# Attention over a graph: ten instead of eight of the sixteen blocks of probabilities are turned by transfers

**Profile.** How to read it: one execution, slowest core, us unless ns; L and a number is a source line. 1 busy time by engine, 2 the same in 40 slices (tenths; PEclk the granted TensorE clock), 3 DMA queues, 4 the chain that set the end, 5 groups by cost and what they waited for, 6 DMA issues and landing times. The chain is left out here.

```text
span 3400.0 us, 83228 instructions
## 1 busy us (share of the span) xinstructions
PE 3326.3 (98%) x30242; PEld 2071.7 (61%) x30242; DVE 2778.1 (82%) x5033; ACT 2759.1 (81%) x4998; POOL 2284.3 (67%) x2296
## 2 busy tenths in 40 slices
PE   6999999999999999999999999999999999999996
PEld 3565666656666565666656666566665656656564
DVE  6778888787887878878788887878878788787877
ACT  5887878879788887878878788787887878788784
POOL 6448667585775857758586675866758577585764
PEclk9999999999999999999999999999999999999999
DMA  5566666766667766677766667666576665766654
GB/s 177 101 130 146 125 138 126 133 147 130 139 120 133 150 130 143 116 134 149 130 146 120 133 136 134 142 134 137 120 133 150 135 142 113 133 149 131 146 106 92
DMA packets 1324677, 452.93 MB, mean 133 GB/s; under 512 B 1239920, under 2 KB 1272688, under 8 KB 1324272
## 3 DMA queue, kind: packets, MB, share of 16 engines
q1 hardware_dynamic: 1324272, 447.62, 65.0%
HBM read 109.84 MB, written 37.75 MB: 43 GB/s over the span
## 5 line engine op out<-in xcount | busy, mean ns | idle before, releaser
L617 DVE CUSTOM_DVE_ANT_0 ps_s<-ps_s,mask,score_scale 128x1024 f32<-128x1024 f32 x1024 | 1278.1, 1290 | 316.0 <-PE ps_s L445 311.8
L1009 POOL TENSOR_TENSOR p_half<-probs_even,p_half 128x1024 f16<-128x1024 f32 x256 | 546.1, 2133 | 526.6 <-ACT p_half L870 526.5
L858 ACT ACTIVATE pt<-ps_t 128x512 f16<-128x512 f32 x1024 | 555.6, 594 | 386.1 <-PE ps_t L456 381.8
L1009 POOL TENSOR_TENSOR p_half<-w_stage,p_half 128x1024 f16<-128x1024 f32 x256 | 547.9, 2140 | 469.1 <-ACT p_half L870 414.0
L474 PE MATMUL ps_o<-pt,v 128*64 128x256 f16 x12288 | 768.3, 275 | 3.4 <-DVE v L657 2.0
L474 PEld LDWEIGHTS ps_o<-pt,v 128*64 128x64 f16 x12288 | 631.2, 110 | 191.0 <-issue 122.3
L608 DVE SCALAR_TENSOR_TENSOR pt<-ps_t,pt 128x512 f16<-128x512 f32 x1024 | 656.8, 683 | 0.5 <-ACT pt L858 0.5
L492 PE MATMUL ps_f<-ht,w_hi 128*128 128x512 f16 x2024 | 643.4, 379 | 2.8 <-DVE q_lo L650 2.5
L445 PE MATMUL ps_s<-k_hi,q_lo 64*128 64x512 f16 x2048 | 395.1, 382 | 32.2 <-ACT probs_even L886 17.6
L445 PE MATMUL ps_s<-k_hi,q_hi 64*128 64x512 f16 x2048 | 390.1, 377 | 0.0
L445 PE MATMUL ps_s<-k_lo,q_hi 64*128 64x512 f16 x2048 | 389.9, 377 | 0.0
(11 more groups left out here) (124 smaller groups left out, 5532.9 us busy)
## 6 DMA issues: line engine op xcount, KB each, us to landing
w_stage<-in_x SPq DMA_DIRECT2D x128, 256.0 KB, 3.5
inv_b<-inv_rows SPq DMA_DIRECT2D x512, 64.0 KB, 2.7
xt<-in_x SPq DMA_DIRECT2D x124, 256.0 KB, 3.4
out<-xt SPq DMA_DIRECT2D x120, 256.0 KB, 3.2
pt<-p_half SPq DMA_TRANSPOSE x512, 4.3
pt<-in_adj SPq DMA_DIRECT2D x2, 2048.0 KB, 18.2
inv_rows<-inv_turned SPq DMA_DIRECT2D x256, 16.0 KB
w_stage<-in_L_gnn_w_qkv SPq DMA_DIRECT2D x4, 768.0 KB, 8.5
```

Source lines behind the costliest of these rows:

```text
L617: nc.vector.tensor_tensor_reduce(ps_s[:, h, :], ps_s[:, h, :], mask[:, j, :], score_scale[:], HUGE, ALU.add, ALU.min, neg_max[:, h:h + 1]) ...
L858: nc.scalar.activation(pt[:, n % 2, 1, 0, half * 4:half * 4 + 4, col:col + P], ps_t[:, half, :, :], ACT.Copy, scale=P_SCALE).then_inc(pt_h ...
L1009: nc.gpsimd.tensor_tensor(p_half[:, g % 2, 1, :], probs[g % 2][:, 0, :], p_half[:, g % 2, 0, :], ALU.subtract).then_inc(p_split, 1)
```

**Starting point.**

| | before |
|---|---|
| median time (lowest, highest) of 3 runs | 3401.93 us (3401.82, 3403.14) |
| the profiled execution: time | 3402.1 us |
| the profiled execution: span | 3400.0 us |
| TensorE matmul busy | 3326.3 us, 98% |
| VectorE busy | 2778.1 us, 82% |
| ScalarE busy | 2759.1 us, 81% |
| GpSimd busy | 2284.3 us, 67% |
| main transfer queue, share of 16 DMA engines | 65.0% |
| granted TensorE clock, mean | 0.997 |

**Reference program.**

```python
h = jnp.maximum(_layernorm(x, axis=-1), 0.0)
qkv = (h @ w_qkv).reshape(b, n, 3, H, hd).transpose(2, 0, 3, 1, 4)
q, k, v = (qkv[0], qkv[1], qkv[2])
attn = jnp.einsum('bhnd,bhmd->bhnm', q, k) * scale
attn = jnp.where(attn_mask[None, None] == 0, -jnp.inf, attn)
attn = jax.nn.softmax(attn, axis=-1)
o = jnp.einsum('bhnm,bhmd->bhnd', attn, v).transpose(0, 2, 1, 3).reshape(b, n, d)
o = o @ w_proj + b_proj
mu = jnp.mean(o, axis=-1, keepdims=True)
var = jnp.mean(jnp.square(o - mu), axis=-1, keepdims=True)
ln = (o - mu) * jax.lax.rsqrt(var + LN_EPS) * ln_gamma + ln_beta
return x + o + ln
```

**Modification.** A tile's probabilities are sixteen blocks of 128 columns, eight of each head. Ten of them (`TURNED`), and no longer eight, are split by ScalarE and GpSimd and turned by the transfer, and six, no longer eight, are turned by TensorE and evicted in one piece in place of two. The turned blocks and the normalised rows `ht` lie in another order in SBUF, with the high and the low half of a block beside each other. The exponential of both heads is grown by the factor 2^14, for which VectorE adds a constant to the second head's maximum. The outputs' residual tiles go through a ring of five buffers, not four, and the projected outputs through three, not two; their standardisation comes three steps after the projection, not two, and the loads and stores are placed at other steps.

```diff
+X_RING = 5
+O_RING = 3
+BLOCKS = 2 * TILES
+TURNED = 10
-LOAD_AT = {22: (0, 0), 24: (1, 0), 26: (2, 0), 28: (3, 0), 4: (4, -1), 5: (5, -1), 7: (6, -1), 9: (7, -1)}
-STORE_AT = {3: 0, 4: 1, 5: 2, 7: 3, 9: 4, 12: 5, 13: 6, 15: 7}
+LOAD_AT = {17: (0, 0), 18: (1, 0), 19: (2, 0), 27: (3, 0), 28: (4, 0), 6: (5, -1), 7: (6, -1), 9: (7, -1)}
+STORE_AT = {4: 0, 5: 1, 6: 2, 8: 3, 10: 4, 13: 5, 14: 6, 16: 7}
-        ht = sb("ht", [P, 2, KT, N], F16)
+        ht = sb("ht", [P, TILES, 2, KT, P], F16)
-        pt = sb("pt", [P, 2, 2, 2, TILES, 2 * P], F16)
-        p_half = sb("p_half", [P, 2, 2, N], F16)
+        pt = sb("pt", [P, 2, 2, BLOCKS, 2, P], F16)
+        p_half = sb("p_half", [P, 2, TURNED, 2, P], F16)
+        blocks = [both.rearrange("p h (t n) -> p (h t) n", n=P) for both in probs]
...
             def turn_probs(g):
-                sp.dma_start(pt[:, n % 2, 0].rearrange("p e t n -> p (e t) n")[:, :, a * P:(a + 1) * P],
-                             p_half[:, a].rearrange("p e n -> p (e n)"), transpose=True).then_inc(p_turned[a], 16)
+                sp.dma_start(pt[:, n % 2, a, 0:TURNED].rearrange("p t e n -> p (t e) n"),
+                             p_half[:, a].rearrange("p t e n -> p (t e n)"), transpose=True).then_inc(p_turned[a], 16)
...
             def transposes(g):
                 pe.wait_ge(exp_ready, 2 * g + 2)
-                for half in range(2):
-                    since(pe, pt_ready, 2 * g - 1 + half)
-                    for i in range(4):
-                        t = half * 4 + i
-                        last = nc.tensor.transpose(ps_t[:, half, i, :], probs[g % 2][:, 1, t * P:(t + 1) * P], ident[:])
-                    last.then_inc(transposed, 1)
+                since(pe, pt_ready, g)
+                for i in range(BLOCKS - TURNED):
+                    last = nc.tensor.transpose(ps_t[:, i, :], blocks[g % 2][:, TURNED + i, :], ident[:])
+                last.then_inc(transposed, 1)
...
             def low_transposed(g):
+                c, a = g // 2 % 2, g % 2
+                dve.wait_ge(pt_high, g + 1)
+                nc.vector.tensor_tensor(pt[:, c, a, TURNED:BLOCKS, 1, :], ps_t[:, 0:BLOCKS - TURNED, :],
+                                        pt[:, c, a, TURNED:BLOCKS, 0, :], ALU.subtract).then_inc(pt_ready, 1)
+            def grow_max(g):
+                dve.wait_ge(masked, 2 * g + 2)
+                nc.vector.tensor_tensor(grown_max[:, g % 2, 1:2], neg_max[:, 1:2], log_scale[:], ALU.add).then_inc(max_grown[1], 1)
...
-                    if two_ago:
-                        standardise(b + two_ago[1], two_ago[0])
+                    if three_ago:
+                        standardise(b + three_ago[1], three_ago[0])
...
             def copy_transposed(g):
-                for half in range(2):
-                    act.wait_ge(transposed, 2 * g + half + 1)
-                    nc.scalar.activation(pt[:, n % 2, 1, 0, half * 4:half * 4 + 4, col:col + P], ps_t[:, half, :, :],
-                                         ACT.Copy, scale=P_SCALE).then_inc(pt_high, 1)
+                act.wait_ge(transposed, g + 1)
+                nc.scalar.activation(pt[:, n % 2, a, TURNED:BLOCKS, 0, :], ps_t[:, 0:BLOCKS - TURNED, :],
+                                     ACT.Copy).then_inc(pt_high, 1)
...
             def high_probs(g):
-                act.wait_ge(exp_ready, 2 * g + 1)
+                act.wait_ge(exp_ready, 2 * g + 2)
                 since(act, p_turned[g % 2], 16 * (g // 2))
-                nc.scalar.activation(p_half[:, g % 2, 0, :], probs[g % 2][:, 0, :], ACT.Copy).then_inc(p_high, 1)
+                nc.scalar.activation(p_half[:, g % 2, :, 0, :], blocks[g % 2][:, 0:TURNED, :], ACT.Copy).then_inc(p_high, 1)
...
             def low_probs(g):
-                nc.gpsimd.tensor_tensor(p_half[:, g % 2, 1, :], probs[g % 2][:, 0, :], p_half[:, g % 2, 0, :],
-                                        ALU.subtract).then_inc(p_split, 1)
+                nc.gpsimd.tensor_tensor(p_half[:, g % 2, :, 1, :], blocks[g % 2][:, 0:TURNED, :],
+                                        p_half[:, g % 2, :, 0, :], ALU.subtract).then_inc(p_split, 1)
```

More of the change, by code:

```diff
@@ L127, in build @@
         ident = sb("ident", [P, P], F32)
-        ht = sb("ht", [P, 2, KT, N], F16)
-        ht_hi, ht_lo = ht[:, 0], ht[:, 1]
+        ht = sb("ht", [P, TILES, 2, KT, P], F16)
         q_hi = sb("q_hi", [P, 2, N], F16)
@@ L139, in build @@
         probs_even = sb("probs_even", [P, 2, N], F32)
-        pt = sb("pt", [P, 2, 2, 2, TILES, 2 * P], F16)
-        p_half = sb("p_half", [P, 2, 2, N], F16)
+        pt = sb("pt", [P, 2, 2, BLOCKS, 2, P], F16)
+        p_half = sb("p_half", [P, 2, TURNED, 2, P], F16)
         ot_hi = sb("ot_hi", [P, PAIRS, N], F16)
         ot_lo = sb("ot_lo", [P, PAIRS, N], F16)
-        xt = sb("xt", [P, RING, D], F32)
-        o_t = sb("o_t", [P, 2, D], F32)
+        xt = sb("xt", [P, X_RING, D], F32)
+        o_t = sb("o_t", [P, O_RING, D], F32)
         h_first = sb("h_first", [P, 2 * D], F16)
@@ L150, in build @@
         neg_max = sb("neg_max", [P, 2], F32)
-        grown_max = sb("grown_max", [P, 2], F32)
+        grown_max = sb("grown_max", [P, 2, 2], F32)
         log_scale = sb("log_scale", [P, 1], F32)
-        heads_scale = sb("heads_scale", [P, 1], F32)
         row_sum = sb("row_sum", [P, RING, 2], F32)
@@ L161, in build @@
         x_aff = sb("x_aff", [P, 2, 4], F32)
-        o_st = sb("o_st", [P, 2, 6], F32)
-        o_mv = sb("o_mv", [P, 2, 2], F32)
-        o_aff = sb("o_aff", [P, 2, 2], F32)
+        o_st = sb("o_st", [P, O_RING, 6], F32)
+        o_mv = sb("o_mv", [P, O_RING, 2], F32)
+        o_aff = sb("o_aff", [P, O_RING, 2], F32)
         minus_half = sb("minus_half", [P, 1], F32)
@@ L190, in build @@
         proj_scale = sb("proj_scale", [P, 1], I32)
-        adj_stage = pt[:].rearrange("p c h e t n -> p (c h e t n)").bitcast(F32).rearrange("p (t n) -> p t n", t=TILES)
+        adj_stage = pt[:].rearrange("p c a t e n -> p (c a t e n)").bitcast(F32).rearrange("p (t n) -> p t n", t=TILES)
         inv_rows = nc.dram_tensor("inv_rows", (2, BLOCK, P), F32).ap()
         ps_s = psum("ps_s", [P, 2, N], F32)
-        ps_t = psum("ps_t", [P, 2, 4, P], F32)
+        ps_t = psum("ps_t", [P, TILES, P], F32)
         ps_o = psum("ps_o", [P, 2 * P], F32)
         ps_f = psum("ps_f", [P, HALF], F32)
-        spare = [ps_f[:], *(ps_t[:, half].rearrange("p a n -> p (a n)") for half in range(2))]
+        spare = [ps_f[:], *(ps_t[:, half * 4:half * 4 + 4].rearrange("p a n -> p (a n)") for half in range(2))]
         late = {2: ps_f[:], 3: ps_s[:, 0, 0:HALF], 4: ps_s[:, 0, HALF:N], 5: ps_s[:, 1, 0:HALF], 6: ps_s[:, 1, HALF:N],
@@ L209, in build @@
         x_first_loaded = sem("x_first_loaded")
-        x_loaded = [sem(f"x_loaded{r}") for r in range(RING)]
-        out_stored = [sem(f"out_stored{r}") for r in range(RING)]
+        x_loaded = [sem(f"x_loaded{r}") for r in range(X_RING)]
+        out_stored = [sem(f"out_stored{r}") for r in range(X_RING)]
         w_loaded = [sem(f"w_loaded{k}") for k in range(KT)]
@@ L233, in build @@
         masked = sem("masked")
-        max_grown = sem("max_grown")
+        max_grown = [sem(f"max_grown{h}") for h in range(2)]
         exp_ready = sem("exp_ready")
@@ L304, in ln_tile, with res_load @@
             return x_next[:, t, :]
[L306 to L313, removed]
+        def res_load(n):
+            return n // X_RING + 1 + (n % X_RING < RING)
         def run(batch):
@@ L324, in load_x_next, with load_res, store @@
                 sp.dma_start(x_next[:, t, :], x_rows[t]).then_inc(x_next_loaded[t // (TILES // 2)], 16)
[L326 to L339, removed]
+            def load_res(n):
+                r = n % X_RING
+                if n >= X_RING:
+                    sp.wait_ge(out_stored[r], 16 * (n // X_RING))
+                elif r < RING:
+                    sp.wait_ge(done["ht"], r + 1)
+                sp.dma_start(xt[:, r, :], x_tiles[n]).then_inc(x_loaded[r], 16)
+            def store(n):
+                r = n % X_RING
+                sp.wait_ge(out_ready, n + 1)
+                sp.dma_start(out_tiles[n], xt[:, r, :]).then_inc(out_stored[r], 16)
             def turn_rows(b, t):
@@ L345, in turn_rows @@
                 sp.wait_ge(h_split, (b - 1) * TILES + t + 1)
-                rows = slice(t * P, (t + 1) * P)
-                sp.dma_start(ht[:].rearrange("p e k n -> p (e k) n")[:, :, rows], h_rows[t],
+                sp.dma_start(ht[:, t].rearrange("p e k n -> p (e k) n"), h_rows[t],
                              transpose=True).then_inc(h_turned[t], 16)
@@ L396, in batch @@
                     if s in STORE_AT and not first:
-                        store(b - 1, STORE_AT[s])
+                        store((b - 1) * TILES + STORE_AT[s])
                     if s in LOAD_AT:
@@ L400, in batch @@
                         if not (first and of < 0 or last and of == 0):
-                            load_res(b + of, t)
```

(135 more changed lines are left out.)

**Estimate beforehand.** TensorE, busy 98% of the span, was taken to bound the kernel: 3402 - 140 (transposes removed) + 50 (lost in full stretches) = 3312 us, with 3266 to 3385 us in 8 of 10 cases.

**Effect.** The kernel needs nearly the same time, 0.15% less.

The changed kernel takes 3396.84 us (median of 20 runs, 3392.34 to 3400.91), the kernel before 3401.74 us beside it (20 runs). The ratio is 0.9985 with a 95% interval of 0.9979 to 0.9991: some 5 us are gained where 90 were forecast.

A forecast was written before the change was run, and what follows sets the result against it.

The forecast's parts named there:

- TensorE sets the pace, and two transposes fewer per tile shorten it: TensorE, busy 98% of the span, bounds the kernel; f32 transposes fall from eight to six per query tile, 0.27 us a tile.
- A quarter of the transposes' 561.6 us, 140 us, is removed: TensorE's two groups of transposes, 281.3 and 280.3 us, lose a quarter: 140 us, giving 3262 us if nothing else bound.
- VectorE gets a tiny addition: Beside TensorE, VectorE saves a little and gets a tiny addition; no time was put on it.
- GpSimd's subtraction becomes 2.67 us and the transfer 5.4 us: Per tile, GpSimd's subtraction of 2.13 us grows by 0.53 us; the transfer that turns a tile goes from 4.3 to about 5.4.
- Some 50 us are lost where ScalarE, the transfers or GpSimd are full: In full stretches, about half of a batch, TensorE's new time can't be reached: three to four us a batch, 50 us in all.
- The stretch in which the next batch's rows are turned: One of the stretches behind the 50 us loss: the transfers already fill theirs (1.03) while these rows are turned.
- the values wait for the transfers in every pair of tiles, 205 us: Probabilities' chain 1.9 us longer; values' matmuls wait 0.8 us in each of 256 pairs, giving 3467 us; chance of slower 0.09.

**Why the prediction was wrong.**

The main cause of the measured outcome: the change put an addition of one element per partition on VectorE, between the second head's maximum and its exponential, and gave it two inputs in SBUF. It was held by GpSimd's running instruction, 520 ns on average and up to 2.48 us, and made the exponential and the next tile's scores late. With the constant in the instruction in place of a tile in SBUF, and nothing else touched, the kernel took 3329.89 us in place of 3396.84: 67 us, most of the missing gain.

Point by point:

- *TensorE sets the pace, and two transposes fewer per tile shorten it.* Right in kind. From the start of one tile's scores to the next, a step without a wait went from 6.44 us (1704.48 to 1710.92 in the trace before) to 6.23 us (1791.64 to 1797.87 after).
- *A quarter of the transposes' 561.6 us, 140 us, is removed.* Mis-sized: they measured 451.9 us afterwards, so 110 us. The time of a group of eight back-to-back transposes (1.09 us in the trace before) holds the tail of the last one, which stays; six took 0.88 us, so one transpose taken away is worth (1.09 - 0.88) / 2 = 0.105 us, not 0.137.
- *VectorE gets a tiny addition.* This step failed, and it decided the outcome. It was judged by its size, and its place and its inputs were not looked at. It lies on the chain scores, maximum, exponential, next scores, and its duration was set by GpSimd. The trace before had a warning: VectorE's scaling of the outputs (L672, 128x512) took anything from 533 to 1491 ns there, and each of the 88 that took over 600 ns ended 278 to 287 ns after the end of a GpSimd instruction.
- *GpSimd's subtraction becomes 2.67 us and the transfer 5.4 us.* They measured 2.62 and 5.0 us.
- *Some 50 us are lost where ScalarE, the transfers or GpSimd are full.* About the right size, in part by luck. With the constant in the addition's instruction the kernel stood 38 us above 3402 - 110 = 3292 us. In the profiled executions TensorE's idle time was 31 us longer than before (104.6 to 73.7), and its matmuls took some 9 us more than 3326.3 - 110. The granted clock was at its lower level, 1.2 GHz, for 45 us of that execution, before for 23 us, all of it in the first 150 and the last 85 us, in which TensorE was busy for 104 and 60 us; the forecast did not count this, and no run separated it. Of the 38 us, 14 came back when the split of one tile, 0.61 us of ScalarE's work and 1.16 us of GpSimd's per batch, was moved out of the stretch of the outputs (3315.92 us). The 24 us left were not taken apart. The stretch in which the next batch's rows are turned, which the forecast counted, gave little: with the one-input addition TensorE idled 0.25 us a batch there, of 1.8 us in a whole batch (means of the batches 3 to 14), and in the ninth batch it was busy for all of 39 us, at a DMA share of 0.84 to 1.01.
- *On the other side: the values wait for the transfers in every pair of tiles, 205 us.* They waited 22.1 us in all in the changed kernel.

With the terms as measured the sum is 3402 - 110 + 38 + 67 = 3397 us. It closes by construction, as 38 and 67 are differences between these runs.

The Trainium skill ("SBUF — State Buffer", section "Who interferes with whom") has a rule that fits the failed step: a VectorE instruction with two SBUF inputs contends with a GpSimd instruction that reads SBUF, over a pair of ports that they share and that is locked for one of them at a time. The traces agree for this addition: with two inputs it took 159 to 2482 ns, with one input 153 to 155 ns. They do not agree for every GpSimd instruction: 44 additions began beside GpSimd's 128x1 power of two SBUF inputs and took 200 ns or less.

**What to carry to other kernels.**

An instruction is not cheap because it is small: ask which chain it is put on, and whether its duration is its own. An addition of a constant between a maximum and its exponential is best written with the constant in the instruction where GpSimd works at the same time; here that alone was worth 67 us. Before putting an instruction on such a chain, look in the trace for one of VectorE's that takes sometimes 0.5 and sometimes 1.5 us with the same shape, and whose end follows that of a GpSimd instruction. And when matmuls are taken out of a back-to-back group, price them by the pace of the group (0.105 us), not by the group's time divided by their number (0.137 us).

**What the runs showed of the hardware.**

VectorE's addition of 128x1 numbers with two inputs in SBUF took up to 2482 ns beside GpSimd, and its end was within 60 ns of the end of a GpSimd instruction in 341 of the 342 cases over 200 ns.

VectorE's subtraction with one input in PSUM and one in SBUF showed nothing of it: L603, 128x768, took 943 to 957 ns in all of its 512 instructions.

One input alone does not make an instruction safe, though. VectorE's scaling of the outputs reads one 128x512 tile in SBUF and two numbers per partition. Its durations (shortest, median, longest, in ns), in the kernel before and in the kernel after:

```profile
L672 DVE TENSOR_SCALAR norm_t<-o_t,o_mv,o_aff x120: 533/1082/1491, 265.6 to 3243.5; 128x512 f32<-128x512 f32 x120
...
L669 DVE TENSOR_SCALAR norm_t<-o_t,o_mv,o_aff x120: 530/652/2051, 275.0 to 3243.7; 128x512 f32<-128x512 f32 x120
```

All that took over 600 ns (88 and 74) began while a GpSimd instruction was running, and ended 278 to 287 ns after the end of one. What this costs was not tried.

Not every GpSimd instruction held the addition: of the 170 that took 200 ns or less, 44 began while GpSimd's 128x1 power (0.55 us, L981) was running, and none of the 342 longer ones did. What sets these apart was not tried.
